# Moving a softmax division by one step on GpSimd, and the router's logits to DVE, in a small vision tower

## The edit

The division of pair p moves from GpSimd's step p to its step p+1, where it stands behind the key mask of pair p+2 and the inverse deviation of pair p-3. The reciprocals of the sums get a second buffer for it. The two GpSimd operations that made a pair's logits become one operation of DVE, behind its sum of exponentials.

```diff
@@ -252,10 +252,9 @@
         pr = [sb(f"pr{i}", [128, HEADS, SLOT]) for i in range(3)]
         prT = [sb(f"prT{i}", [128, HG, 128]) for i in range(2)]
         den = sb("den", [128, HEADS])
-        rden = sb("rden", [128, HEADS])
+        rden = [sb(f"rden{i}", [128, HEADS]) for i in range(2)]
         oT = sb("oT", [HALF + 1, 2, 128])
         row = [sb(f"row{i}", [128, ROW]) for i in range(4)]
-        lscaled = sb("lscaled", [128, EXPERTS])
         logits = sb("logits", [128, PAIRS, EXPERTS])
 
         s_ps = ctx.enter_context(nc.psum_tensor("s_ps", [128, 2 * 512], F32))
@@ -967,7 +966,7 @@
             def divide(p):
                 pool.wait_ge(rden_done, p.n + 1)
                 x = pr[p.n % 3][:, :, 0:SEQ]
-                pool.tensor_tensor(x, x, rden[:].unsqueeze(2).to_broadcast([128, HEADS, SEQ]), ALU.mult).then_inc(p_done, 1)
+                pool.tensor_tensor(x, x, rden[p.par][:].unsqueeze(2).to_broadcast([128, HEADS, SEQ]), ALU.mult).then_inc(p_done, 1)
 
             def inverse_deviation(var, ve, rs, n, ready, ve_sem, done):
                 pool.wait_ge(ready, n + 1)
@@ -995,22 +994,13 @@
                     at_least(pool, v_sb, b.n - 3)
                     pool.tensor_tensor(sd1[b.ring][:], ve1[:], rs1[b.par][:], ALU.mult).then_inc(sd1_done, 1)
 
-            def scale_logits(p):
-                pool.wait_ge(rs2_done, p.n + 1)
-                pool.tensor_tensor(lscaled[:], row[p.ring][:, DIM:EXT], row[p.ring][:, RSTD:RSTD + 1].to_broadcast([128, EXPERTS]),
-                                   ALU.mult).then_inc(lscaled_done, 1)
-                pool.wait_ge(lscaled_done, p.n + 1)
-                pool.tensor_tensor(logits[:, bass.ds(p.n, 1), :].rearrange("p a e -> p (a e)"), lscaled[:], brouter_sb[:], ALU.add)\
-                    .then_inc(lg_done, 1)
-
             def body(pair):
                 if p := pair(1):
                     mask_k(p)
                 if p := pair(-4):
                     inverse_deviation(row[p.ring][:, VAR:VAR + 1], ve2[:], row[p.ring][:, RSTD:RSTD + 1], p.n,
                                       mv2_done, ve2_done, rs2_done)
-                    scale_logits(p)
-                if p := pair(0):
+                if p := pair(-1):
                     divide(p)
 
             attention_steps(block_body, body)
@@ -1118,8 +1108,8 @@
                 dve.wait_ge(exp_done, p.n + 1)
                 dve.tensor_reduce(den[:], pr[p.n % 3][:, :, 0:SEQ], AX, ALU.add).then_inc(den_done, 1)
                 dve.wait_ge(den_done, p.n + 1)
-                at_least(dve, p_done, p.n)
-                dve.reciprocal(rden[:], den[:]).then_inc(rden_done, 1)
+                at_least(dve, p_done, p.n - 1)
+                dve.reciprocal(rden[p.par][:], den[:]).then_inc(rden_done, 1)
 
             def statistics(p, src, bn, mv, src_done, bn_sem, mv_sem):
                 dve.wait_ge(src_done, p.n + 1)
@@ -1134,6 +1124,11 @@
                 at_least(dve, row_out[p.ring], p.quad * 32)
                 at_least(dve, lg_done, p.n - 3)
                 dve.tensor_tensor(row[p.ring][:, 0:EXT], pj_ps, hin[p.ring][:], ALU.add).then_inc(h1_done, 1)
+
+            def scale_logits(p):
+                dve.wait_ge(rs2_done, p.n + 1)
+                dve.scalar_tensor_tensor(out=logits[:, p.n, :], in0=row[p.ring][:, DIM:EXT], scalar=row[p.ring][:, RSTD:RSTD + 1],
+                                         in1=brouter_sb[:], op0=ALU.mult, op1=ALU.add).then_inc(lg_done, 1)
 
             def row_statistics(p):
                 statistics(p, row[p.ring][:, 0:DIM], bn2, row[p.ring][:, MEAN:VAR + 1], h1_done, bn2_done, mv2_done)
@@ -1336,6 +1331,8 @@
                     sum_rank(ranked)
                 if p := pair(0):
                     sum_exps(p)
+                if p := pair(-4):
+                    scale_logits(p)
                 if now is not None:
                     top_choice(now)
                 if split is not None:
```

## What the kernel has to compute

```python
h = tokens(x)                                    # 5 shifted copies, LayerNorm, projection to 192
a = layernorm(h)
q, k, v = split_heads(a @ w_attn + b_attn)       # 12 heads of 16
w = softmax(einsum('bhsd,bhtd->bhst', q, k) / sqrt(16))
h = h + merge(einsum('bhst,bhtd->bhsd', w, v)) @ w_proj + b_proj
x = layernorm(h)
logits = x @ Ws + bs                             # 8 experts
route, prob = argmax(softmax(logits)), max(softmax(logits))
h = h + (gelu(x @ W1[route] + b1[route]) @ W2[route] + b2[route]) * prob
```

## Where the time went without the edit

| | before |
|---|---|
| time, median of 3 (lowest to highest) | 461.97 us (457.81 to 465.93) |
| the profiled execution: time, span | 456.53 us, 454.6 us |
| PE busy | 408.3 us (90%) |
| PE weight loads busy | 370.5 us (81%) |
| DVE busy | 270.0 us (59%) |
| ScalarE (ACT) busy | 235.0 us (52%) |
| GpSimd (POOL) busy | 229.9 us (51%) |
| chain that ended last, by engine | PE 72%, DVE 12%, POOL 5%, issue 3%, ACT 2% |
| mean granted TensorE clock | 0.971 |

### Its profile

How to read it: one execution, slowest core, us unless ns; L and a number is a source line. 1 busy time by engine, 2 the same in 40 slices (tenths; PEclk the granted TensorE clock), 3 DMA queues, 4 the chain that set the end, 5 groups by cost and what they waited for, 6 DMA issues and landing times.

```text
span 454.6 us, 13464 instructions
## 1 busy us (share of the span) xinstructions
PE 408.3 (90%) x4289; PEld 370.5 (81%) x4290; DVE 270.0 (59%) x817; ACT 235.0 (52%) x619; POOL 229.9 (51%) x568
## 2 busy tenths in 40 slices
PE   4799989999999999999977971989999999999992
PEld 3599779989899798998875851989999999999991
DVE  4875666776877868767776488724333434343421
ACT  2368866878768687687655331023333342424340
POOL 4034545666666666676665351424545455555322
PEclk9999989999999999999999895899999999999997
DMA  8965535546555465444232121344655545455520
GB/s 219 331 205 151 178 110 170 144 141 187 161 143 134 142 188 161 144 141 150 84 109 82 49 59 56 92 134 127 168 176 160 191 130 190 149 190 155 184 80 7
DMA packets 35634, 65.61 MB, mean 144 GB/s; under 512 B 5158, under 2 KB 23014, under 8 KB 35578
## 3 DMA queue, kind: packets, MB, share of 16 engines
q1 hardware_dynamic: 32360, 58.92, 43.1%
q0 software_dynamic: 3072, 5.76, 4.4%
q10 hardware_dynamic: 146, 0.22, 0.2%
HBM read 52.58 MB, written 13.03 MB: 144 GB/s over the span
## 4 chain that ended last, share of the span: by engine, by line
PE 72%; DVE 12%; POOL 5%; issue 3%; ACT 2%; DMA 2%; SPq 2%; POOLq 0%; DVEq 0%; ACTq 0%
PE p_ps L793 14%; PE y_ps L555 11%; PE p_ps L602 7%; PE y_ps L775 5%; PE s_ps L775 5%; PE s_ps L635 4%; PE j_ps L695 3%; PE p_ps L608 3%; PE s_ps L781 3%; PE o_ps L682 3%; PE y_ps L781 3%; PE p_ps L666 3%; DVE pr L1114 3%; DVE smx L1109 3%; PE p_ps L756 2%
## 5 line engine op out<-in xcount | busy, mean ns | idle before, releaser
L555 PE MATMUL y_ps<-weff,x_mem 121*128 121x193 f32 x400 | 70.4, 328 | 0.1
L793 PE MATMUL p_ps<-w_sb,qk_all 128*128 x384 | 69.6, 331 | 0.0
L555 PEld LDWEIGHTS y_ps<-weff,x_mem 121*128 121x128 f32 x400 | 65.6, 191 | 0.6 <-issue 0.6
L793 PEld LDWEIGHTS p_ps<-w_sb,qk_all 128*128 128x128 f32 x384 | 61.6, 190 | 2.7 <-issue 0.4
L935 ACT ACTIVATE qk_all<-s_ps,b_sb 128x128 f32<-128x128 f32 x96 | 26.5, 375 | 66.9 <-PE s_ps L781 66.9
L827 ACT ACTIVATE sq<-x_mem 121x1024 f32<-121x1024 f32 x25 | 51.7, 2077 | 0.7 <-DMA x_mem<-xcol 0.7
L935 ACT ACTIVATE qk_all<-y_ps,b_sb 128x128 f32<-128x128 f32 x96 | 26.5, 374 | 46.9 <-PE y_ps L781 46.9
L871 ACT ACTIVATE pr<-pr 128x588 f32<-128x588 f32 x32 | 22.6, 705 | 52.5 <-DVE pr L1114 52.5
L1041 POOL DMA_INDIRECT out<-qk_all,s_at x32 | 32.3, 1008 | 29.2 <-POOL s_at L1038 29.2
L602 PE MATMUL p_ps<-xnT,wqkv_sb 97*128 97x128 f32 (+1 forms) x300 | 40.6, 285 | 6.0 <-ACT xnT L836 6.0
L1030 POOL DMA_INDIRECT qk_all<-token_rows,g_at x32 | 32.0, 999 | 26.0 <-POOL g_at L1027 24.9
(11 more groups left out here) (172 smaller groups left out, 864.9 us busy)
## 6 DMA issues: line engine op xcount, KB each, us to landing
x_mem<-w SPq DMA_DIRECT2D x32, 576.0 KB
x_mem<-xcol SPq DMA_DIRECT2D x25, 512.0 KB, 4.2
token_embed<-emb SPq DMA_DIRECT2D x24, 292.0 KB, 2.3
vb<-token_embed SPq DMA_DIRECT2D x64, 73.5 KB
w_sb<-w SPq DMA_DIRECT2D x24, 192.0 KB, 3.0
w_sb<-wtok SPq DMA_DIRECT2D x8, 336.0 KB, 6.4
token_rows<-row SPq DMA_DIRECT2D x64, 39.0 KB
hin<-token_embed SPq DMA_DIRECT2D x64, 38.3 KB
```

What stands on the lines that cost most here:

```text
L555: pe.matmul(y[:, 0:DIM + 1], xt[b.ring][:, c, :], weff[:, c, :], start=(c == 0), stop=(c == CHUNKS - 1))
L793: mm = pe.matmul(out_ps[t.par][:, 0:DIM], hT[t.par][:, f, :], w2_sb[:, bass.ds(e, 1), f, :].rearrange("p e d -> p (e d)"), start=(f == 0), ...
```

## Measured

Change in run time: +2.4%.

The kernel became slower: 473.01 us median against 462.92 us for the kernel before, both as the median of 4 runs. The ratio is 1.0244, 95% interval 1.0137 to 1.0352, so the slowdown is clear of noise, but not whether it is over 2%. The forecast was 464.0 us, with a range that ended at 469.0.

A forecast was written before the change was run, and what follows sets the result against it. The prediction took TensorE to bound the tower's attention and summed 462.0 + 3 (late transposes) - 2 (sooner logits) + 1.5 (end of the attention) to about 464. It predicted 464.0 us, range 458.5 to 469.0.

The forecast's parts named there:

- TensorE bounds the attention: Tower's attention: TensorE is the limit, busy 29.20 us of the 30 us stretch read; GpSimd, at 19.12 us, has room.
- work taken from GpSimd is worth nothing by itself: Tower's attention: work taken from GpSimd counts only where a TensorE wait ends on it.
- The place: Where two pair steps follow with no embedding block between, about seven times: transposes come about 0.7 us later.
- the price of these waits: Pair steps with no block between: seven times 0.7 is 5 us, some 2 us hidden in existing waits, leaving 3 us.
- The end of the attention: Last pair's transposes: its division follows a later inverse deviation, up to 2.5 us later; 1.5 us put in.
- The 2 us that sooner logits were to give back: Same places: logits come sooner without the 0.69 us scaling, giving perhaps 2 us back on router and token statistics chains.
- The forecast's own terms: Whole kernel: 462.0 + 3 - 2 + 1.5, given as about 464 us.
- The rival that was named for the slower side: Every one of 32 steps: earlier division holds up DVE, 0.3 us more each, 474 us; slower by over 2% had 0.05.

## Afterwards

### Why the prediction was wrong

The kernel slowed from 462.92 to 473.01 us because GpSimd's division comes one step too late for ten of the 32 pairs: those whose probabilities TensorE transposes in the second of two pair steps with no embedding block between, seven in the course of the attention and three at its end. With those ten divided in their own step and all others late, the kernel took 461.76 us (458.75 us for the kernel before beside it); with only those ten late it took 475.16 us. Eight of the ten make TensorE wait, 7.6 us in all, and behind the six of these waits that stand in the course of the attention it runs at half its clock. The two traces lie 16.5 us apart: TensorE is busy 14.1 us longer with the same 4289 instructions, at a mean granted clock of 0.936 instead of 0.971, and idle only 2.4 us longer.

- That TensorE bounds the attention, and that work taken from GpSimd is worth nothing by itself, was right. GpSimd's busy time fell by 13.6 us and the kernel got slower.
- The place was right too: the forecast had the transposes waiting 0.7 us where two pair steps follow each other, and up to 2.5 us at the end. The trace shows 0.65 to 0.85 us in six of the seven places, and 1.12 and then 1.72 us at the end.
- The step that failed is the price of these waits. The forecast took seven times 0.7 us, let 2 us of it hide in waits that TensorE has anyway, and kept 3 us: it priced a wait by its length and had no term for the clock behind it. Over the whole kernel the waits alone were no larger than that: the new ones are 7.6 us, but others got shorter, the one for the embedding's transposed block from 6.0 to 4.5 us, and TensorE's idle time grew by 2.4 us. The rest of the loss in the traces is the clock's. Two cycles around such a place, from one embedding block's transpose to that of the second block after it, took 20.36 us before and 22.49 us after: 0.9 us more in the first, and 1.2 us more in the next, which runs in part at the lower clock. TensorE's granted clock was 1.00 there before; after the change TensorE idled 1.6 of 4 us instead of 0.9, and then the clock stood at 0.50 for about 3 us. Behind the last of the seven places the traces are 13.3 us apart, where 3 were forecast; 2.7 of these come in one stretch with the same instructions and idle time, at a mean clock of 0.52 instead of 0.79.
- The Trainium skill ("TensorE: Matmul & The Clock Gate", "What's actually happening") says that the clock has two levels and that TensorE's recent activity releases the full one. The trace agrees in such a place: 1.00 of full behind 0.9 us of idle time in 4 us, and 0.50 behind 1.6 us. Filling the last of these gaps alone with unused transposes did not bring the time down (472.54 us), so the share of the clock in the loss was read from the traces and not isolated by a run.
- The end of the attention was put at 1.5 us, as the wait of the last pair alone. It lost 3.2 us, as the pair before the last waits too, 1.12 us. The trace of the kernel before has that wait: the inverse deviation ahead of that pair's moved division ended at 264.44 us, and with 1.18 us for the division the transposes, which began at 264.66 us, come 1.0 us later.
- The 2 us that sooner logits were to give back did not come, and the logits were not sooner: in the place read here they were there 2.65 us behind the start of the step's scores, against 2.53 us before, since DVE's operation was held until the division ended. With DVE's logits alone, and the division in its old place, the kernel took 467.58 us against 460.74 us. Why that half costs anything by itself is open; in its trace the loss stands in one cycle, where the clock was 0.76 instead of 1.00 and TensorE was not idle for longer.
- The forecast's own terms add to 464.5 us, which it gave as 464.
- The rival that was named for the slower side had nearly the right time, 474 us, by luck, as its mechanism was another: DVE held up by the division in each step. DVE was held, 966 ns for the logits operation where it takes 181 ns with the division in its old place. But with the logits back on GpSimd and only the division late the kernel took 474.4 us, and with 22 late divisions and the operation still at 731 ns it took 461.76 us. That hold is not what made the kernel slower.
- A second order of GpSimd's work, the late division ahead of the inverse deviation, took the transposes' wait away and was as slow (471.47 us): there the division held an integer operation of DVE for 0.92 us ahead of the next scores, and TensorE's gap at those scores was 1.07 us, where the change has 0.40 us.

### What to carry to other kernels

In a software pipeline, a stage that is put one step later has to be checked where the steps are shortest, not in the usual step: here 22 of 32 pairs had room for it (461.76 us with these alone late, ratio 1.0101, interval 0.9992 to 1.0209), and the other ten made the loss. A wait on a bounding TensorE is priced with the clock behind it: here a place with 0.8 us of wait lost 2.1 us. And an operation moved off a slow engine is priced next to what that engine then does at the same time, not by its own size.

### What the runs showed of the hardware that was not expected

A 128x8 DVE operation that began just behind GpSimd's 1.18 us division ended with it: 1.08 us, against 181 ns on the mean in the kernel where the division is back in its old place. An int32 operation of 128x4 took 0.92 us beside the division, and 0.22 us in the kernel before, where the division does not run beside it. The Trainium skill ("GPSIMD Engine Reference", "Key points") says that GpSimd shares its SBUF interfaces with VectorE, and names contention with DVE instructions in a 2-port mode or with two SBUF inputs. The logits operation has two such inputs, and the trace agrees, with the whole operation held until the division ends. The int32 operation has one; whether it ran in a 2-port mode no trace here shows.

TensorE's clock fell to 0.50 within a place where TensorE was idle for 1.6 of 4 us, but never for more than 0.8 us at a time. It stood there from 189 to 192 us, with TensorE busy all the time, and was at 0.99 in the 3 us behind.
